# Extra bf16 products behind the right-hand-side updates of a chunked delta-rule kernel

**Profiler page.** The page is one execution under the profiler, slowest core; times in us unless marked ns, Lnnn a source line. Parts: engine busy times, 40 slices in busy tenths (PEclk is TensorE's granted clock), DMA queues, the critical chain, the costliest instruction groups (busy, mean ns, idle before and its releaser), DMA issues.

```text
span 1696.8 us, 32194 instructions; the slowest of 8 cores (1659.4 to 1696.8 us)
## 1 busy us (share of the span) xinstructions
PE 1288.5 (76%) x9792; PEld 693.0 (41%) x9792; DVE 988.3 (58%) x2435; ACT 773.1 (46%) x2059; POOL 993.6 (59%) x882
## 2 busy tenths in 40 slices
PE   0488889898985167688888788887887888888853
PEld 0144444444443044445444444544453454444421
DVE  1336676774642046666666666576667666665752
ACT  0155666656563133444444445345444444443432
POOL 6122645553322837665966868768759669577422
PEclk9799999999998556555555655555556555555556
DMA  9944544435354898455575485485565655853000
GB/s 153 186 128 131 169 144 158 157 124 174 109 165 130 177 197 182 106 107 137 122 152 116 118 169 113 104 177 115 119 147 124 141 131 117 159 120 85 26 25 25
DMA packets 184688, 222.29 MB, mean 131 GB/s; under 512 B 86819, under 2 KB 107587, under 8 KB 184522
## 3 DMA queue, kind: packets, MB, share of 16 engines
q1 hardware_dynamic: 176570, 207.61, 50.5%
q0 software_dynamic: 7952, 12.62, 4.9%
HBM read 168.49 MB, written 63.96 MB: 137 GB/s over the span
## 4 chain that ended last, share of the span: by engine, by line
PE 59%; DVE 12%; issue 11%; ACT 6%; POOL 5%; DMA 3%; SPq 2%; another core or an unknown queue 1%; DVEq 0%; POOLq 0%; ACTq 0%
PE bank L739 11%; PE bank L997 10%; PE bank L921 10%; PE bank L911 4%; PE bank L969 3%; PE bank L957 3%; PE bank L979 3%; PE bank L884 3%; PE bank L900 3%; DMA w_v<-Wv 3%; DVE p_ L1537 2%; PE bank L1000 2%; PE bank L765 1%; DVE p_ L1541 1%; PE bank L988 1%
## 5 line engine op out<-in xcount | busy, mean ns | idle before, releaser
L1537 DVE TENSOR_TENSOR p_<-tx_,bank 128x128 f32<-128x128 f32 x256 | 73.1, 286 | 299.3 <-PE bank L921 217.0
L921 PE MATMUL bank<-bd,utc 64*64 64x64 f32 (+3 forms) x1280 | 191.8, 391 | 70.2 <-DVE p_ L1541 33.9
L1232 ACT ACTIVATE bd<-ad,hm 128x96 f32<-128x96 f32 (+1 forms) x512 | 186.9, 419 | 40.0 <-DMA sqk<-qm_ 39.6
L911 PE MATMUL bank<-idf,u_ 128*64 128x128 f32 x224 | 88.3, 394 | 147.6 <-ACT u_ L1218 87.6
L921 PEld LDWEIGHTS bank<-bd,utc 128*64 128x64 f32 (+1 forms) x1280 | 100.4, 199 | 195.0 <-issue 193.1
L569 POOL TENSOR_TENSOR kd_<-kh_,gneg_ 128x1024 f32<-128x1024 bf16 x16 | 30.4, 1901 | 245.7 <-PE bank L765 192.8
L665 POOL TENSOR_TENSOR pd<-are,tx_ 128x512 f32<-128x512 f32 (+2 forms) x96 | 164.2, 1711 | 0.0
L1208 ACT COPY utc<-bank 64x128 f32<-64x128 f32 x224 | 57.9, 259 | 229.7 <-PE bank L911 229.7
L1218 ACT COPY u_<-bank 128x32 f32<-128x32 f32 x224 | 40.6, 181 | 235.7 <-DVE p_ L1547 234.9
L997 PE MATMUL bank<-wo_,ct 128*128 128x512 bf16 x256 | 138.5, 599 | 1.4 <-ACT ct L1278 1.4
L997 PE MATMUL bank<-wf_,ct 128*128 128x512 bf16 x256 | 127.8, 599 | 3.4 <-ACT ct L1303 3.4
(11 more groups left out here) (194 smaller groups left out, 3222.5 us busy)
## 6 DMA issues: line engine op xcount, KB each, us to landing
are<-sdc SPq DMA_DIRECT2D x64, 1024.0 KB, 14.1
x_<-x SPq DMA_DIRECT2D x16, 512.0 KB, 7.1
sk<-k_ SPq DMA_DIRECT2D x16, 512.0 KB, 6.9
skt<-kt_ SPq DMA_DIRECT2D x16, 512.0 KB, 3.0
sqt<-qt_ SPq DMA_DIRECT2D x16, 512.0 KB, 4.2
sa<-am_ SPq DMA_DIRECT2D x16, 512.0 KB, 5.0
sqk<-qm_ SPq DMA_DIRECT2D x16, 512.0 KB, 6.0
lkt<-skt SPq DMA_DIRECT2D x32, 256.0 KB, 15.9
```

The lines of the kernel that those rows point to most:

```text
L911: e.transpose(P_UT[0:64, 0:128], s_u[:, (c % 2) * 64:(c % 2 + 1) * 64], s_idf[:]).then_inc(*tick("utf", (w, c)))
L921: mm = e.matmul(r[h2 * 64:(h2 + 1) * 64, :, lo * 8:hi * 8], s_utc[0:k1, u0 + h2 * 64:u0 + (h2 + 1) * 64], bd[:, h2, :, (lo - 1) * 8:(hi - ...
L1232: block = e.activation(out=bd[:, :, hp], in_=ad, func=AF.Copy, scale=s_hm[:, hp:hp + 1])
L1537: first = e.tensor_tensor(p1, sq4(t3, 0), row4(r3[:, :, 0:4]), ALU.mult)
```

**Old kernel.**

| | before |
|---|---|
| time, median of 3 runs | 1696.64 us (1690.43 to 1700.78) |
| profiled execution: its own time, its span | 1698.37 us, 1696.8 us |
| TensorE matmul, busy | 1288.5 us (76%), 9792 matmuls |
| VectorE, ScalarE, GpSimd, busy | 988.3 us, 773.1 us, 993.6 us |
| spans of the 8 cores | 1659.4 (core 7) to 1696.8 us (core 1) |
| granted TensorE clock, mean of the span, per core | 0.673 (core 1) to 0.713 (core 5) |
| chain that ended last, by engine | TensorE 59%, VectorE 12%, issue 11%, ScalarE 6%, GpSimd 5% |

**Computes.**

```python
def step(S, inp):                      # per head, 64 x 64 state, 2048 steps
    k_t, q_t, v_t, beta_t, a_t = inp
    S = S * a_t[..., None, None]
    kv_mem = jnp.einsum('bhd,bhde->bhe', k_t, S)
    delta = (v_t - kv_mem) * beta_t
    S = S + k_t[..., :, None] * delta[..., None, :]
    y_t = jnp.einsum('bhd,bhde->bhe', q_t, S)
    return (S, y_t)
...
x = x + layernorm(attention(layernorm(x)))     # q, k, v, gate, beta: 1024 x 1024 projections; 16 heads
x = x + layernorm(ffn(layernorm(x)))           # one product, inputs and weights on a 6-bit grid by blocks of 32
```

**Change tried.** Behind the update of the next chunk's right-hand sides, in every slot but 4 and 11 (and not in slots 7 and 15, which do not go through `spread`), TensorE issues two products (even chunk) or one (odd chunk) of the bf16 identity with 512 columns of the output projection's weights, into P_SU. Nothing reads what they write, and they signal nothing. They come ahead of the slot's second piece of `post`.

```diff
             e.wait_ge(*at("ute", (w, c)))
             take_off(w, c, c + 1, c + 2).then_inc(*tick("rc", (w, c + 1)))
+            if slot not in (4, 11):
+
+                for n in range(2 - c % 2):
+                    e.matmul(P_SU[:], s_idb[:], s_wo[:, n * 512:(n + 1) * 512], start=True, stop=True,
+                             skip_group_check=True)
             post(q, slot, 1)
             if c in (1, 3, 5):
```

**After the run.** Run time went down by 4.7%.

The kernel became faster: the ratio of the time after to the time before is 0.953 (95% interval 0.947 to 0.960), which on 1695.56 us before is about 1616 us, a gain of 80 us. Two of the four runs after (1663.62 and 1675.48 us) show a lower clock on the cores of one or both dies and are left out, so the median of 1641.79 us over all four isn't used; the two others took 1612.29 and 1619.96 us, and the profile is of the second of these.

The account below looks back on a forecast made before the run. The prediction took stage two's serial chain, mostly TensorE at the lower clock, to bound the kernel. A higher clock (-110 us) and the added products (+40 us) gave -70 us, about 1630 us, range 1530 to 1735 us.

Parts of the forecast that it names:

- That TensorE bounds stage two, mostly at the lower clock (0.53 to 0.59): Stage two's serial chunk chain: most of the waiting around one window is TensorE's own, nearly always at 1.2 GHz.
- That wide products make rises of the clock common: Stage two: wide products in nearly every chunk lift the clock from 0.53 to about 0.75, worth -110 us.
- stretches that leave TensorE no idle time: Stage two: one clock rise came in a stretch without TensorE idle time and held over 10 us; wide products make more.
- Five microseconds per hundredth of clock: Whole span: estimated time saved per 0.01 of clock, from cores 1 and 7, 0.06 and 37.4 us apart; 22 x 5 = 110 us.
- The price of the added products, +40 us once the clock is up: Stage two: 304 added products at about 0.4 us each, 120 us, two thirds of it in gaps, leaving +40 us.
- the prediction's slower ending: Stage two's clock stays near 0.53, about half of 169 us finds a gap: about 1780 us; slower by over 1%, 0.26.
- 0.56 us from busy time over count: Stage two: one 512-column bf16 product takes 133.2/240 = 0.56 us, so 304 of them cost 169 us at the lower clock.

**Why the prediction was right.**

It said 1630 us with a gain of 70 us, because the extra products would raise TensorE's clock in stage two and this would give more (110 us) than they cost (40 us); the gain was 80 us, at about 1616 us.

**The main cause: the granted clock of stage two rose from 0.53 to 0.59 (by core) to 0.79 or 0.80, and this gave more than the added products cost.** With 304 products in the same places, 512 columns wide but only 3 partitions high, the clock stayed at 0.54 to 0.55 and the kernel took 1757.6 us, 64 us more than before; with the full products it takes about 1616 us. A second three-partition run, with the first 3 rows of the change's own operands in place of ones and zeros, took 1758.1 us at 0.53 to 0.56. Each taken against the kernel before in its own runs (1693.2 and 1695.6 us), -80 = +64 - 144: the products cost 64 us where the clock stays down, and 144 us lie between that and the same number of products that bring it up. The chain fits: TensorE's share of it fell from 59% to 41% with the change, and rose to 67% with the three-partition products, as here on the page of that kernel.

```profile
PE 67%; issue 8%; DVE 8%; POOL 5%; ACT 5%; DMA 3%; SPq 3%; another core or an unknown queue 1%; POOLq 0%; DVEq 0%; ACTq 0%
PE bank L1002 12%; PE bank L739 10%; PE bank L921 10%; PE bank L944 6%; PE bank L911 4%; PE bank L900 4%; PE bank L974 3%; PE bank L962 3%; PE bank L884 3%; DMA w_v<-Wv 3%; PE bank L984 3%; PE bank L1005 2%; PE bank L765 1%; PE bank L993 1%; PE bank L729 1%
```

**That TensorE bounds stage two, mostly at the lower clock (0.53 to 0.59)**: right. Had TensorE been off the path, products that only filled its time would have cost nothing, and they cost 64 us.

**That wide products make rises of the clock common**: right, and the size was put too low, 0.75 for 0.79. Between 640 and 1400 us core 1 has 9 rises before and some 30 after. With one product behind every update that had one or two (192 instead of 304) the clock was 0.70 to 0.74 and the kernel took 1639 us; with products in every second window alone (160) it was 0.66 to 0.68 and took 1642 us. In that last run the eight transposes that close a window took 1.03 us at the end of a window with the products and 1.91 us at the end of one without.

**Why they do, stretches that leave TensorE no idle time**: not borne out. Of the 380 steps of 2 us between 640 and 1400 us on core 1, TensorE was busy throughout in 118 before, and 112 of these read 0.50. The three-partition products made 162 such steps, 145 of them at 0.50, and the clock stayed down; the full products left only 64, and it rose. So what raised the clock was in the products themselves, in their 128 partitions and perhaps the values on them, and not in the gaps that they filled. The reason given would have forecast the same rise for the three-partition products; that the change has products of the kind that works was, by that reason, luck.

**Five microseconds per hundredth of clock**, an estimate from two cores of the trace before (37.4 us for 0.06, so 6.2 rounded down): near what came. Between the three-partition products and the full ones lie 144 us and 0.25 of clock, 5.8 us per hundredth. This holds the shortening of the added products themselves.

**The price of the added products, +40 us once the clock is up**: not measured by itself. At the lower clock it is 64 us; the prediction's slower ending (the clock stays down, half of 304 x 0.56 = 169 us finds no gap, 1780 us) came out as 1757.6 us. In the kernel after they (line 944) are 2% of the chain that ended last, 2% of 1618.4 us or about 32 us. That is a reading and no price: in the three-partition run the chain holds 6%, 106 us, for a measured price of 64 us. The total of the sum is thus better confirmed than its terms: between the slowest cores, 0.53 before and 0.79 after, the clock rose by 26 hundredths and not by the 22 assumed, which at 5 us each and with +40 us would have made -90 us, where -80 us came.

One product was mis-sized: the prediction took 0.56 us from busy time over count. In a row the step is shorter. The timeline of the kernel after has added products alone and in pairs (start, us, what); the first two lie at the lower clock and the last two at the higher.

```profile
1003.55 1.03 PE L944 MATMUL bank<-wo_,idb 128*128 128x512 bf16 x2
...
1027.82 0.61 PE L944 MATMUL bank<-wo_,idb 128*128 128x512 bf16 x1
```

```profile
1009.87 0.61 PE L944 MATMUL bank<-wo_,idb 128*128 128x512 bf16 x2
...
1021.79 0.39 PE L944 MATMUL bank<-wo_,idb 128*128 128x512 bf16 x1
```

A pair takes 1.03 - 0.61 = 0.42 us more than a single one at the lower clock, and 0.61 - 0.39 = 0.22 us more at the higher. At 0.42 us the 304 products are 128 us, half of which is the 64 us measured at the lower clock; by 0.56 us it would be well under half. Whether the step or the share on the path was put too high, no run separates. The Trainium skill, page "TensorE: Matmul & The Clock Gate", section "Wait — 56ns, not 53.3ns?", gives 426.7 and 215.7 ns from start to start for 512 columns at the two levels; the trace agrees to 0.01 us.

The Trainium skill, page "TensorE: Matmul & The Clock Gate", section "What's actually happening", says that the clock's ratio was only ever half or full in the three kernels in which it was measured. The trace agrees: steps of 2 us read 0.50 or 1.00 except where a switch falls into one. By these readings 0.79 means 58% of the time at the upper level, (0.79 - 0.50)/0.50.

**What to carry to other kernels.**

Where TensorE is on the critical path and its rows show the lower clock in spite of a high busy share, the clock is a term of the sum of its own: look in the trace for the stretches in which it rose, and price both levels from one shape that occurs at both. Useless work can pay there, but only if the granted clock of the run rises with it; here products of as many columns but three partitions cost 64 us and brought nothing. To tell the clock from placement, keep the places and the columns and take away what raises the clock.

**What the runs showed of the hardware.**

A product of 3 partitions and 512 columns holds TensorE about as long as one of 128 partitions at the same clock: with three partitions of ones and a zero bias it took 0.51 us of busy time (the rows below, core 5, 121.6/237) beside 0.56 us for a dense piece (108.0/192) in the same stretch, and a pair of them took 1.03 us where a single one took 0.60 us, 0.43 us more, as against 0.42 us with 128 partitions. Yet the one left the clock of stage two at 0.54 to 0.55 and the other went with 0.79; whether the values on the three partitions were zeros or the weights made no difference (1757.58 and 1758.14 us). Not shown is whether 128 partitions of zeros would raise the clock.

```profile
L944 PE MATMUL bank<-b_,one 3*128 3x512 bf16 x237 | 121.6, 584 | 0.0
L1002 PE MATMUL bank<-wo_,ct 128*128 128x512 bf16 x192 | 108.0, 614 | 0.0
```

TensorE's busy share didn't tell the clock here: it was 760.21 us of 860 at a clock of 0.55 on core 1 with three partitions, and 650.89 us of 860 at 0.79 on core 4 of the changed kernel.
